# A fused attention and mixture-of-experts block on 8 cores: the first three gates of tile 0 by tanh instead of Silu, the Silu table loaded one step later, the shared scale moved behind the shared down projection, and four engine orders rewritten

## The chip, the cores and the metric

The kernel runs on the 8 cores of one Trainium2 chip. Each core computes one of the 8 batch entries by itself; no core talks to another. The metric is the device time in microseconds of the slowest core. Each core has five engines that run their own instruction lists in order and meet only at semaphores: TensorE (PE: matmuls and transposes), VectorE (DVE), ScalarE (ACT), GpSimd (POOL) and SyncE (SP, which only issues DMAs here).

## The reference, cut to what matters

For one batch entry, `x` is 256 tokens by 128 features. The block is a cross attention with 16 heads of 8 features, a residual, and a mixture of experts with 16 routed experts of 64 features and one shared expert of 128:

```
x = x + attn(layernorm(x), ctx)            # 16 heads, softmax over 256 keys
h = layernorm(x)
s = sigmoid(h @ router.T);  pick 4 of 16 experts out of the 2 best of 4 groups
w = s[picked] / sum(s[picked]) * 2.5
routed = sum_e w[e] * (silu(h @ gate_e.T) * (h @ up_e.T)) @ down_e.T
shared =              (silu(h @ gate_s.T) * (h @ up_s.T)) @ down_s.T
out = x + routed + shared
```

All 16 experts are computed for all tokens; the weight of one that was not picked is zero.

## The kernel before, in words

The 256 tokens are two tiles of 128 (`t` = 0, 1). Attention is cut into 16 units `u`, eight for each tile: a unit is one row quadrant of two head groups. For every unit the scores are made on PE (`scores`), the maximum is taken on DVE (`maxima`, L920), the maximum is subtracted on POOL (`shift`, L315) or inside the exponential on ACT (`early_exps`, L713), PE transposes the 128x256 scores twice (`turn`, L476), ACT copies or exponentiates them out of PSUM (`keep_prob`, L721 and L723), and PE multiplies them with the values, four units at a time (`weigh`, L497). `keep_o`, `turn_o`, `over_sums`, `turn_back`, `keep_o_t`, `project_o` and `residual` finish the attention of a tile; `variance2`, `centre2` (L977), `rsqrt2` (POOL), `half_rstd`, `turn_x` (PE, L529), `keep_x2` (ACT) and `low_x2` (DVE, L986) normalize it and turn it for the expert part.

The expert part has 10 stages `i`, five for each tile: the shared expert (`i` = 0 and 5, 128 features, with the router in the same matmul), then four stages of four routed experts (256 features). A stage is `gate_up(i)` on PE (three matmuls, high and low parts), the gate's nonlinearity on ACT (`silu`, L760), `hidden(i)` on DVE (gate times up), the weight of the expert (`weigh_hidden`, on POOL or DVE), `turn_hidden(i)` and `keep_hidden(i)` (transposed to `hid_t`), and `project_down(i)` on PE. `gate_up` reads weights split into a high part (`high_weights`, ACT, L747) and a low part (`low_weights`, POOL, L340). The routing is 13 small steps a tile on DVE, `routing(t, 0)` to `routing(t, 12)`; step 9 leaves `e_w`, the experts' weights. The normalization's factor `rstd2` is not applied to the tokens: it enters as the scale of the activations and, for the shared expert, in `hidden` (L1051).

The sigmoid of the router is made from a tanh (`tanh(t)`, L753), which needs no other table on ACT than the exponentials do. Silu needs another one, so `silu_table()` (L773) runs a Silu of one column ahead of the first real one, and the load of the table stands in front of it.

The order on each engine is written out by hand as a list of calls at the end of each engine's block (`half_bias()`, `add_bias()`, `shift(1)` and so on). An engine executes its list in order, so an instruction that waits holds everything behind it. Four PSUM banks hold the results of `gate_up`, so `gate_up(i)` waits for `hidden(i - 4)`; two hold what `turn_hidden` writes, so `turn_hidden(i)` waits for `keep_hidden(i - 2)`.

## Time and profile before

| | us |
|---|---|
| median of 3 runs | 48.45 (48.37 to 48.55) |
| the profiled execution, its own time | 48.37 |
| its span on the slowest core (core 3), first to last instruction | 46.6 |
| spans of the other cores | 45.9 to 46.5 |
| busy in the span: PE / DVE / ACT / POOL | 41.7 / 32.4 / 32.5 / 24.4 |
| granted TensorE clock | 1.0 on all cores |

The time of an execution is the span and 1.8 us around it. Busy shares are averages over very different stretches; what waits for what is read from the chain of waits and from the instructions in order of time. In the timeline a line begins with its start and its duration in us, and DVE and ACT accept the next instruction a little before the one ahead has ended, so the step from one start to the next can be shorter than a duration. Where the answer names a PE, ACT, DVE or POOL in brackets, the engine had been idle for that long, and the name is what it waited for.

### The profile page before, as it was taken

To read this page: it belongs to the slowest core of one execution; us is meant where nothing else is said; L and a number is where in the kernel's file an instruction comes from. 1 tells how busy PE (TensorE), PEld (TensorE's weight loads), DVE (VectorE), ACT (ScalarE), POOL (GpSimd) and SP (SyncE) were. 2 spreads that over 40 slices of the span, in tenths; PEclk is the share of its full clock that TensorE was granted. 3 is DMA by queue.
4 is the path that set the end of the run, shared out by engine and by line. 5 is a ranking of instruction groups with operands and counts; after the bars stand their busy time and mean duration, and the time that the engine had idled before them with its cause. 6 is when DMAs were issued, how large, how long until landed. Compare 5 with 4: busy or idle time off the path is not lost.

```text
span 46.6 us, 1171 instructions; the slowest of 8 cores (45.9 to 46.6 us)
## 1 busy us (share of the span) xinstructions
PE 41.7 (89%) x381; PEld 32.7 (70%) x381; DVE 32.4 (70%) x170; ACT 32.5 (70%) x78; POOL 24.4 (52%) x38
## 2 busy tenths in 40 slices
PE   2999979999999799999998999998899999999800
PEld 1334549776959578878768798874589888899700
DVE  1403954799979959979971821899998999994020
ACT  0561944908998999999879989999457648385000
POOL 3940410700799999799999795003939000560000
PEclk9999999999999999999999999999999999999999
DMA  0087679998930000000000000000000000000102
GB/s 0 0 282 193 45 170 245 237 249 329 380 135 16 0 14 0 0 0 0 0 0 0 14 0 0 7 0 0 0 0 0 14 0 0 0 0 0 56 0 63
DMA packets 1478, 2.85 MB, mean 61 GB/s; under 512 B 176, under 2 KB 960, under 8 KB 1472
## 3 DMA queue, kind: packets, MB, share of 16 engines
q1 hardware_dynamic: 1296, 2.57, 19.9%
q10 hardware_dynamic: 176, 0.20, 1.2%
q8 instruction: 3, 0.05, 0.5%
q14 instruction: 3, 0.02, 0.2%
HBM read 2.65 MB, written 0.13 MB: 60 GB/s over the span
## 4 chain that ended last, share of the span: by engine, by line
PE 52%; DVE 14%; POOL 10%; ACT 8%; DMA 8%; issue 3%; DVEq 0%
PE ps_e L476 13%; DMA x_in<-x 8%; POOL sco L315 7%; PE ps_o L497 7%; PE ps_e L575 5%; DVE sco L920 5%; PE ps_c L593 4%; PE ps_o L593 4%; PE ps_s L554 3%; PE ps_s L558 3%; PE ps_s L555 3%; ACT L773 3%; PE ps_s L457 2%; ACT prob L723 2%; POOL rstd L309 2%
## 5 line engine op out<-in xcount | busy, mean ns | idle before, releaser
L315 POOL TENSOR_TENSOR sco<-sco,mx 128x512 f32<-128x512 f32 x11 | 11.2, 1037 | 3.0 <-DVE mx L920 3.0
L476 PE MATMUL ps_e<-ident,sco 128*128 128x128 f32 x64 | 9.1, 278 | 0.6 <-POOL sco L315 0.3
L476 PEld LDWEIGHTS ps_e<-ident,sco 128*128 128x128 f32 x64 | 6.9, 141 | 1.9 <-issue 0.9
L340 POOL TENSOR_TENSOR gate_up_low<-gate_up_t,gate_up_high 128x512 fp32r<-128x512 f32 (+1 forms) x5 | 5.9, 1182 | 3.6 <-ACT gate_up_high L747 3.6
L723 ACT ACTIVATE prob<-ps_e 128x512 f32<-128x512 f32 x11 | 6.3, 595 | 0.4 <-PE ps_e L476 0.3
L920 DVE CUSTOM_DVE_ANT_0 sco<-ps_s,mid_sb 128x256 f32<-128x256 f32 x16 | 5.8, 419 | 0.8 <-PE ps_s L457 0.8
L920 DVE CUSTOM_DVE_ANT_0 sco<-ps_s,mask_in 128x256 f32<-128x256 f32 x16 | 5.7, 420 | 0.3 <-PE ps_s L457 0.3
L760 ACT ACTIVATE g_act<-ps_s,rstd 128x256 f32<-128x256 f32 (+1 forms) x10 | 4.5, 454 | 1.8 <-PE ps_s L558 1.7
L382 PE MATMUL ps_s<-zeros 128*128 128x512 bf16 (+1 forms) x12 | 4.4, 561 | 0.9 <-POOL zeros L291 0.9
L348 POOL TENSOR_TENSOR hid_w<-hid,e_w 128x256 f32<-128x256 f32 x4 | 2.8, 721 | 4.0 <-DVE e_w L1033 3.9
L497 PE MATMUL ps_o<-prob,v_ext 128*32 128x128 f32 x128 | 4.8, 276 | 0.0
L713 ACT ACTIVATE sco<-sco,mx 128x256 f32<-128x256 f32 x10 | 4.5, 504 | 0.1
L554 PE MATMUL ps_s<-gate_up_high,x_high 128*128 128x512 f32 (+2 forms) x11 | 4.6, 416 | 0.0
L779 ACT COPY hid_t<-ps_e 128x256 f32<-128x256 f32 (+1 forms) x9 | 3.2, 360 | 1.8 <-PE ps_e L575 1.7
L497 PEld LDWEIGHTS ps_o<-prob,v_ext 128*32 128x32 f32 x128 | 3.7, 109 | 0.6 <-issue 0.3
L558 PE MATMUL ps_s<-gate_up_high,x_low 128*128 128x512 f32 (+2 forms) x11 | 3.9, 356 | 0.0
L382 PEld LDWEIGHTS ps_s<-zeros 128*128 128x128 bf16 x12 | 1.6, 144 | 3.2 <-issue 2.2
L555 PE MATMUL ps_s<-gate_up_low,x_high 128*128 128x512 f32 (+2 forms) x11 | 3.9, 353 | 0.0
L575 PE MATMUL ps_e<-ident,hid_w 128*128 128x128 f32 x16 | 3.0, 281 | 0.2 <-DVE hid_w L1079 0.2
L721 ACT COPY prob<-ps_e 128x512 f32<-128x512 f32 x5 | 2.9, 586 | 0.2 <-PE ps_e L476 0.2
L1055 DVE TENSOR_TENSOR hid<-g_act,ps_s 128x256 f32<-128x256 f32 x7 | 2.8, 414 | 0.1
L747 ACT CAST gate_up_high<-gate_up_t 128x512 fp32r<-128x512 f32 (+1 forms) x5 | 2.9, 571 | 0.0
(132 smaller groups left out, 90.6 us busy)
## 6 DMA issues: line engine op xcount, KB each, us to landing
gate_up_t<-w_gate_up SPq DMA_DIRECT2D x1, 768.0 KB, 10.6
down_t<-w_down SPq DMA_DIRECT2D x1, 576.0 KB, 11.5
gate_up_t<-w_gate_up SPq DMA_DIRECT2D x1, 392.0 KB, 8.7
mid_sb<-middle SPq DMA_DIRECT2D x1, 328.5 KB, 6.1
front_sb<-front ACTq DMA_DIRECT2D x1, 192.0 KB, 3.7
x_in<-x SPq DMA_DIRECT2D x1, 128.0 KB, 3.5
mask_in<-mask SPq DMA_DIRECT2D x1, 128.0 KB, 3.4
out<-y_sb SPq DMA_DIRECT2D x2, 64.0 KB, 1.6
```

Source lines behind the costliest of these rows:

```text
L315: nc.gpsimd.tensor_tensor(sco[:, u, at], sco[:, u, at], mx[:, u, at].unsqueeze(2).to_broadcast([P, len(heads), S]), ALU.subtract).then_inc ...
L340: nc.gpsimd.tensor_tensor(gate_up_low[:, cols], gate_up_t[:, cols], gate_up_high[:, cols].bitcast(f32), ALU.subtract).then_inc(weights_low, 1)
L382: nc.tensor.matmul(bank[:, 0:cols], zeros[:].to_broadcast([P, P]), zeros[:].to_broadcast([P, cols]), start=True, stop=True)
L476: last = nc.tensor.transpose(ps_e[u % 2][:, at:at + P], sco[:, u, n, k * P:(k + 1) * P], ident[:])
L497: last = nc.tensor.matmul(ps_o[r * ROWS:(r + 1) * ROWS, n * P:(n + 1) * P], v_ext[:, k, h, :], prob[:, u, n, k, :], start=(k == 0), stop=( ...
L554: nc.tensor.matmul(out, x2_high[:, t, :], gate_up_high[:, cols], start=True, stop=False)
L555: nc.tensor.matmul(out, x2_high[:, t, :], gate_up_low[:, cols], start=False, stop=False)
L558: last = nc.tensor.matmul(out, x2_low[:, t, :], gate_up_high[:, cols], start=False, stop=True)
L575: last = nc.tensor.transpose(turn_banks[i % 2][:, m * P:(m + 1) * P], src[:, t, c * P:(c + 1) * P], ident[:])
L713: last = nc.scalar.activation(sco[:, u, n, :], sco[:, u, n, :], ACT.Exp, bias=mx[:, u, n:n + 1], scale=-1.0)
L723: last = nc.scalar.activation(prob[:, u, early:2].rearrange("p n k s -> p (n k s)"), ps_e[u % 2][:, early * S:2 * S], ACT.Exp, scale=-1.0)
L920: nc.vector.tensor_tensor_reduce(out=sco[:, u, n, :], in0=ps_s[u % PER_QUAD][:, n * S:(n + 1) * S], in1=mask_of[tile_of(u)], scale=-1.0, s ...
```

## The change

It has four parts.

1. The gates of stages 0, 1 and 2 are made with `silu(z) = z/2 * (1 + tanh(z/2))`. ACT computes only the tanh of half the gate (`gate_tanh`), a new DVE instruction (`swish`) computes (tanh + 1) times the gate from PSUM, and `hidden` multiplies by the up part and by half of `rstd2`. So `hidden(1)` and `hidden(2)` are now instructions with a scalar operand, as `hidden(0)` was, and there are three more instructions on DVE.
2. `gate_tanh(0)` stands ahead of `silu_table()` on ACT; the other two stand behind it.
3. The factor `rstd2` of the shared expert moves out of `hidden(5)`, which becomes a plain product, and out of `hidden(0)`, which keeps only what the second gate factor needs. It is applied in `add_shared(t)`, behind the shared down projection.
4. The orders of PE, ACT, DVE and POOL are rewritten.

```diff
+TANH_STAGES = 3
...
+            def gate_tanh(i):
+                t, p = divmod(i, PARTS)
+                act.wait_ge(gate_up_done, i + 1)
+                if p == 0:
+                    act.wait_ge(half_ready, t + 1)
+                nc.scalar.activation(g_act[:, t, features_of(p)], gate_of(i), ACT.Tanh, scale=rstd2_half[:, t:t + 1]).then_inc(silu_done, 1)
...
+            def swish(i):
+                t, p = divmod(i, PARTS)
+                gates = g_act[:, t, features_of(p)]
+                dve.wait_ge(silu_done, i + 1)
+                if p == 0:
+                    dve.wait_ge(r_tanh_ready, t + 1)
+                nc.vector.scalar_tensor_tensor(out=gates, in0=gates, scalar=1.0, in1=gate_of(i), op0=ALU.add, op1=ALU.mult)\
+                    .then_inc(swished[i], 1)
...
             def hidden(i):
-                dve.wait_ge(silu_done, i + 1)
-                if p == 0:
-                    dve.wait_ge(r_tanh_ready, t + 1)
-                    last = nc.vector.scalar_tensor_tensor(out=hid_of, in0=up_of(i), scalar=rstd2[:, t:t + 1], in1=gates,
+                if i < TANH_STAGES:
+                    dve.wait_ge(swished[i], 1)
+                    last = nc.vector.scalar_tensor_tensor(out=hid_of, in0=up_of(i), scalar=rstd2_half[:, t:t + 1], in1=gates,
                                                           op0=ALU.mult, op1=ALU.mult)
                 else:
+                    dve.wait_ge(silu_done, i + 1)
+                    if p == 0:
+                        dve.wait_ge(r_tanh_ready, t + 1)
                     last = nc.vector.tensor_tensor(hid_of, gates, up_of(i), ALU.mult)
...
             def add_shared(t):
-                nc.vector.tensor_tensor(x1_shared[:, t, :], ps_down[t][0], x1[:, t, :], ALU.add).then_inc(x1_shared_ready, 1)
+                nc.vector.scalar_tensor_tensor(out=x1_shared[:, t, :], in0=ps_down[t][0], scalar=rstd2[:, t:t + 1], in1=x1[:, t, :],
+                                               op0=ALU.mult, op1=ALU.add).then_inc(x1_shared_ready, 1)
...
             tanh(0)
+            gate_tanh(0)
             silu_table()
             keep_o(3)
-            silu(0)
-            silu(1)
             high_weights(4)
-            silu(2)
+            gate_tanh(1)
+            gate_tanh(2)
```

The instructions as they stand on the engines, at the places that matter below. First POOL in the middle of the attention, before; `gate_up_low` is `low_weights`, `sco<-sco,mx` a `shift`:

```order
L329 TENSOR_TENSOR x_bias<-x_in,mid_sb 128x256
L315 TENSOR_TENSOR sco<-sco,mx 128x512 x2
L340 TENSOR_TENSOR gate_up_low<-gate_up_t,gate_up_high 128x272
L315 TENSOR_TENSOR sco<-sco,mx 128x512 x6
L340 TENSOR_TENSOR gate_up_low<-gate_up_t,gate_up_high 128x512
```

The same place now:

```order
L331 TENSOR_TENSOR x_bias<-x_in,mid_sb 128x256
L317 TENSOR_TENSOR sco<-sco,mx 128x512 x6
L342 TENSOR_TENSOR gate_up_low<-gate_up_t,gate_up_high 128x272
L317 TENSOR_TENSOR sco<-sco,mx 128x512 x2
L342 TENSOR_TENSOR gate_up_low<-gate_up_t,gate_up_high 128x512
```

The first `low_weights` has moved behind the shifts of units 3, 5, 6 and 7. On ACT the `high_weights` that feed them have moved back by one place each in the same way, and `high_weights(4)` has moved ahead of the gates of stages 1 and 2.

Second, VectorE behind the router's maximum over groups, before. `g_rep` and `e_pad` are routing steps 5 and 6, `e_max`, `e_rep`, `e_w` and `e_guard` steps 7 to 10; `den` and `o_sb` are `over_sums(3)`; `hid` is `hidden`, `hid_w` is `weigh_hidden(1)`:

```order
L1017 MAX g_max<-g_pad 128x8
L1019 MATCH_REPLACE g_rep<-g_max,g_pad 128x10
L1023 SCALAR_TENSOR_TENSOR e_pad<-g_rep,sc 128x16
L1051 SCALAR_TENSOR_TENSOR hid<-ps_s,rstd,g_act 128x128
L1028 MAX e_max<-e_pad 128x8
L1030 MATCH_REPLACE e_rep<-e_max,e_pad 128x20
L948 RECIPROCAL den<-ps_c 128x8
L950 TENSOR_TENSOR o_sb<-ps_c,den 128x64
L1033 SCALAR_TENSOR_TENSOR e_w,e_sum<-e_rep,sig_rstd 128x16
L1036 TENSOR_SCALAR e_guard<-rstd,e_sum 128x1
L1055 TENSOR_TENSOR hid<-g_act,ps_s 128x256 x2
L1079 TENSOR_TENSOR hid_w<-hid,e_w 128x256
```

The same place now; `g_act<-g_act,ps_s` is the new `swish`:

```order
L1060 SCALAR_TENSOR_TENSOR g_act<-g_act,ps_s 128x128
L1029 MATCH_REPLACE g_rep<-g_max,g_pad 128x10
L1070 SCALAR_TENSOR_TENSOR hid<-ps_s,rstd_half,g_act 128x128
L1033 SCALAR_TENSOR_TENSOR e_pad<-g_rep,sc 128x16
L1038 MAX e_max<-e_pad 128x8
L958 RECIPROCAL den<-ps_c 128x8
L960 TENSOR_TENSOR o_sb<-ps_c,den 128x64
L1060 SCALAR_TENSOR_TENSOR g_act<-g_act,ps_s 128x256
L1040 MATCH_REPLACE e_rep<-e_max,e_pad 128x20
L1070 SCALAR_TENSOR_TENSOR hid<-ps_s,rstd_half,g_act 128x256
L1043 SCALAR_TENSOR_TENSOR e_w,e_sum<-e_rep,sig_rstd 128x16
L1060 SCALAR_TENSOR_TENSOR g_act<-g_act,ps_s 128x256
```

`e_guard` and `hidden(2)` have left this place for later ones, and three `swish` have come in; `weigh_hidden(1)` is the row behind the last one shown.

Third, TensorE around `turn_x(1)` (`ps_c<-ident,xc`) and the first stage of tile 1 (the three 128x272 matmuls, `gate_up(5)`), before:

```order
L529 MATMUL ps_c<-ident,xc 128x128
L575 MATMUL ps_e<-ident,hid_w 128x128 x2
L593 MATMUL ps_o<-down_t,hid_t 128x128 x2
L554 MATMUL ps_s<-gate_up_high,x_high 128x272
L555 MATMUL ps_s<-gate_up_low,x_high 128x272
L558 MATMUL ps_s<-gate_up_high,x_low 128x272
```

and now:

```order
L531 MATMUL ps_c<-ident,xc 128x128
L595 MATMUL ps_o<-down_t,hid_t 128x128 x2
L556 MATMUL ps_s<-gate_up_high,x_high 128x272
L557 MATMUL ps_s<-gate_up_low,x_high 128x272
L560 MATMUL ps_s<-gate_up_high,x_low 128x272
```

`turn_hidden(2)` (`ps_e<-ident,hid_w`) no longer stands between them: it has moved behind `gate_up(6)`. `gate_up(4)` has moved ahead of `turn_hidden(1)`.

## Rows read from the trace of the kernel before

**Rows 1.** The page's fourth part: shares of the chain that ended last.
```profile
PE 52%; DVE 14%; POOL 10%; ACT 8%; DMA 8%; issue 3%; DVEq 0%
```

**Rows 2.** Busy time by stretch: stretch, its length, then each engine's busy us (instructions).
```profile
12.00:28.00 16.00, 15.29 (x205) 12.69 (x205) 12.54 (x66) 15.19 (x36) 15.42 (x16) 1.00 0.08 31
...
30.10:34.00 3.90, 3.47 (x19) 2.43 (x18) 3.66 (x21) 2.91 (x9) 1.83 (x2) 1.00 0.00 0
34.00:36.00 2.00, 2.00 (x16) 1.82 (x15) 1.72 (x8) 1.46 (x5) 1.21 (x3) 1.00 0.00 0
36.00:42.00 6.00, 6.00 (x44) 5.36 (x43) 5.77 (x33) 3.73 (x11) 1.59 (x3) 1.00 0.01 3
```

**Rows 3.** The chain in order of time: start, us, what.
```profile
13.95 0.73 POOL gate_up_low L340
...
33.12 0.63 DVE hid_w L1079
```

**Rows 4.** POOL in order of time: start, duration, line, operation.
```profile
18.96 2.04 POOL L315 TENSOR_TENSOR sco<-sco,mx 128x512 f32<-128x512 f32 x2 [0.29 <-DVE mx L920]
...
25.44 1.04 POOL L315 TENSOR_TENSOR sco<-sco,mx 128x512 f32<-128x512 f32 x1
...
32.17 1.28 POOL L340 TENSOR_TENSOR gate_up_low<-gate_up_t,gate_up_high 128x512 fp32r<-128x512 f32 x1 [3.57 <-ACT gate_up_high L747]
...
33.40 0.80 POOL L348 TENSOR_TENSOR hid_w<-hid,e_w 128x256 f32<-128x256 f32 x1
...
35.55 0.61 POOL L348 TENSOR_TENSOR hid_w<-hid,e_w 128x256 f32<-128x256 f32 x1
```

**Rows 5.** ACT in order of time.
```profile
15.00 1.06 ACT L723 ACTIVATE prob<-ps_e 128x512 f32<-128x512 f32 x2
...
23.84 0.60 ACT L723 ACTIVATE prob<-ps_e 128x512 f32<-128x512 f32 x1 [0.31 <-PE ps_e L476]
...
28.66 0.29 ACT L753 ACTIVATE r_tanh<-ps_s,rstd_half 128x16 f32<-128x16 f32 x1
28.97 1.28 ACT L773 ACT_TABLE_LOAD   x1
...
30.37 0.35 ACT L729 COPY o_raw<-ps_o 128x256 f32<-128x256 f32 x1
...
31.48 0.61 ACT L747 CAST gate_up_high<-gate_up_t 128x512 fp32r<-128x512 f32 x1
```

**Rows 6.** PE (matmuls) and PEld (weight loads) in order of time.
```profile
15.74 1.10 PE L476 MATMUL ps_e<-ident,sco 128*128 128x128 f32 x8 [0.30 <-POOL sco L315]
...
27.06 1.04 PE L476 MATMUL ps_e<-ident,sco 128*128 128x128 f32 x8
...
34.99 0.27 PE L529 MATMUL ps_c<-ident,xc 128*128 128x128 f32 x1
...
35.70 0.36 PE L554 MATMUL ps_s<-gate_up_high,x_high 128*128 128x272 f32 x1
...
40.51 0.20 PEld L575 LDWEIGHTS ps_e<-ident,hid_w 128*128 128x128 f32 x2 [0.16 <-DVE hid_w L1079]
```

**Rows 7.** DVE in order of time.
```profile
28.98 0.17 DVE L1000 TENSOR_SCALAR sig<-r_tanh 128x16 f32<-128x16 f32 x1 [1.02 <-ACT r_tanh L753]
...
31.03 0.35 DVE L1051 SCALAR_TENSOR_TENSOR hid<-ps_s,rstd,g_act 128x128 f32<-128x128 f32 x1
31.30 0.17 DVE L1028 MAX8 e_max<-e_pad 128x8 f32<-128x20 f32 x1
...
32.24 0.21 DVE L1036 TENSOR_SCALAR e_guard<-rstd,e_sum 128x1 f32<-128x1 f32 x1
32.37 0.74 DVE L1055 TENSOR_TENSOR hid<-g_act,ps_s 128x256 f32<-128x256 f32 x2
33.03 0.70 DVE L1079 TENSOR_TENSOR hid_w<-hid,e_w 128x256 f32<-128x256 f32 x1
...
34.51 0.29 DVE L977 TENSOR_SCALAR xc<-x,mv 128x128 f32<-128x128 f32 x1
...
36.42 0.42 DVE L1079 TENSOR_TENSOR hid_w<-hid,e_w 128x256 f32<-128x256 f32 x1
```

More of the change, by code:

```diff
@@ L809, in _ @@
             keep_prob(6)
+            high_weights(2)
             keep_prob(7)
+            early_exps(12)
+            keep_prob(8)
+            keep_o(1)
             high_weights(3)
-            early_exps(12)
-            keep_o(1)
-            keep_prob(8)
             keep_prob(9)
@@ L1157, in _ @@
             variance2(1, 1)
+            variance2(1, 2)
             centre2(1)
-            variance2(1, 2)
             add_shared(0)
+            hidden(2)
+            half_rstd(1)
+            low_x2(1)
             hidden(3)
-            low_x2(1)
             hidden(4)
-            half_rstd(1)
             weigh_hidden(4)
```

75 lines of the change are left out of this document (38 added, 37 removed).

## The prediction, made before the changed kernel ran

> **What bounds the kernel now.** I read the chain of waits first, then the busy time by stretch, then the timelines of the engines around each edit. The chain lies on TensorE for half of the span [rows 1], but by stretch there are three kernels. From 12 to 28 us, the attention of both tiles, PE, ACT and POOL are busy for 15.3, 15.2 and 15.4 of 16 us [rows 2]: nothing there is worth more than the 0.6 to 0.8 us for which each was idle. From 30.1 to 34 PE is idle for 0.43 us and VectorE works 3.66 of 3.9: here the routing, the first gates and the normalization of tile 1 meet, and PE waits for `hid_w` of stage 1 (the chain has that instruction at 33.12) [rows 2, 3]. From 34 on PE never stops (2.00 of 2, 6.00 of 6) [rows 2]; VectorE is at 5.77 of 6 in the same stretch, 0.23 us from being the bound. So the end moves only with what is done ahead of about 35 us, or if VectorE's additions push PE off its feet later.
>
> **The change, part by part.** All starts are those of the profiled execution.
>
> *1. The middle of the attention.* The chain has `low_weights(0)` with 0.73 us at 13.95, between the second and third shift [rows 3]; PE stood 0.30 us for POOL ahead of 15.74 [rows 6]. With it gone from there the third shift ends at 14.96, and `turn(3)` waits next for its PSUM bank, which `keep_prob(1)` frees: it is the first of the two in [rows 5] at 15.00, each 0.60 long, so 15.60. That gives 0.15 us, not 0.73. Later ACT stood 0.31 us for PE ahead of 23.84 [rows 5]; `turn(8)` ahead of `weigh(1)` brings that transpose and the next one forward, and `high_weights(3)` falls into the hole. Together 0.46. POOL does not gain with them: its total is the same, `low_weights(0)` fills the 0.29 us for which it stood ahead of 18.96, and its last shift still ends at 25.44 + 1.04 = 26.48 [rows 4]. The transposes that need it run at 27.06 [rows 6], so POOL allows 0.58. I take **−0.45 us**, between −0.58 (POOL) and 0; a loss of up to 0.3 can be had too, if the hole at 23.84 doesn't open where the 0.61 us `high_weights(3)` now stands. `half_bias` now ends near 28.6 and the routing needs it: the routing starts at 28.60 instead of 28.53 (28.98 − 0.45): **+0.07**.
>
> *2. ACT around the table.* `gate_tanh(0)` takes one step of 0.3 us (tanh to load is 0.31) [rows 5] ahead of the load. The load is as long as before and stands in the same row of work; so `keep_o(3)`, at 30.37, comes at 30.37 − 0.45 + 0.3 = 30.2. In return the gates of stages 0 and 1 are no longer ahead of `high_weights(4)`: it starts near 30.5 instead of 31.48, and POOL's `low_weights(4)` near 31.15 instead of 32.17 [rows 4, 5]. `gate_up(4)` can then fill PE's hole ahead of `turn_hidden(1)`. The three tanh cost ACT what three Silu did; nothing on ACT after 30 is a bound (2.91 of 3.9 busy) [rows 2].
>
> *3. VectorE from the router's tanh to `centre2(1)`.* It takes 34.51 − 28.98 = 5.53 us before [rows 7]. Steps are start to start. A `swish` of 128 columns is like `hidden(0)`: 31.30 − 31.03 = 0.27. One of 256 columns is not in the trace. The plain product of that width steps (33.03 − 32.37) / 2 = 0.33, and twice the narrow one would be 0.54; I take 0.40, near the first, since only the scalar operand is new. So +0.27 + 2 × 0.40 for the `swish`, +0.07 for `hidden(1)`, −0.33 for `hidden(2)` and −0.13 for `e_guard` (32.24 to 32.37), which move behind: +0.68. Against it: the small routing steps depend on one another, and an instruction put between two of them runs where VectorE waited; laid out one by one this saves 0.33. Then `weigh_hidden(1)`: it took 0.70 us at 33.03 and 0.42 at 36.42 [rows 7]. The long one lay beside POOL's `low_weights(4)`, which ended at 32.17 + 1.28 = 33.45, and ended itself 0.28 later [rows 4]. Now POOL is through by 32.4, so −0.29. `variance2(1, 2)` ahead of `centre2(1)` costs 0.09. Sum **+0.15**; with the three wide new steps at 0.33 or 0.54 each, −0.06 or +0.57.
>
> That place is where the Trainium skill bears: "SBUF — State Buffer", sections "SBUF: two separate sides" and "Who interferes with whom", says that VectorE and GpSimd share one pair of ports under an exclusive lock, and that a VectorE tensor_tensor with both inputs in SBUF contends with a GpSimd instruction that reads SBUF. By that rule the 0.70 is a wait for POOL, and the trace agrees with it (0.28 us after POOL's end). It also says where the changed order may meet POOL again, which is a rival below.
>
> *4. `turn_x(1)` and behind it.* `centre2(1)` then starts at 34.51 − 0.45 + 0.07 + 0.15 = 34.28 and ends 0.29 later; PE is free by 34.1 and waits. `turn_x(1)` starts at 34.60 instead of 34.99 [rows 6]: −0.39. Before, 0.71 us lay from there to `gate_up(5)` at 35.70 [rows 6], filled by two more jobs; now `turn_hidden(2)` is not among them, and `gate_up(5)` waits for `x2_low(1)`, behind `add_shared(0)`, `hidden(2)` and `half_rstd(1)` on VectorE (0.27, 0.40 and 0.09). The 0.22 us of `turn_hidden(2)` are owed later, and two pairs of `gate_up` that ran back to back are broken up, 0.1 in all. From there PE is full: +0.24 of −0.39. What is left is **−0.15**.
>
> *5. VectorE and POOL once more.* `weigh_hidden(4)` on VectorE now comes at about 36.1, while POOL does `weigh_hidden(3)` behind `weigh_hidden(2)` (0.61 each, from 35.3) [rows 4]; before, POOL was done by 35.55 + 0.61 = 36.16 and VectorE started at 36.42 [rows 4, 7]. As at 33.03, VectorE loses about 0.25, and it has little slack up to `weigh_hidden(6)`, which PE already waited for (0.16 us at 40.51) [rows 6]: **+0.1**, between 0 and +0.25.
>
> *6. The rest at nothing.* The first 12 us: the stores of keys and queries are shuffled, but the first scores wait for the last query projection on PE in either order. `add_shared` with a scalar (+0.07 twice) and `hidden(5)` without (−0.07) lie in step 4 and behind it, hidden by PE. The last instruction on the chain waits for PE's last `project_down`, with no edit after it.
>
> **Sum.** −0.45 in the middle is worth −0.39 at `turn_x(1)`, −0.15 behind `gate_up(5)` and −0.05 at the end: 48.37 − 0.05 = 48.32. The profiled execution is 0.08 under the median of 48.45, so the median comes to about 48.4; I write **48.35**, since some of the dependent waits in step 3 may be filled better than I laid them out. Its own range is 48.1 to 48.6. The measurement tells a difference of about 0.5%, 0.24 us, so this is no change.
>
> **The rivals.**
> - *VectorE hides its additions* (faster). For: nearly every routing step waits for the one before, and I counted only those next to a new instruction as filled; PE's 0.43 us of idle time from 30.1 to 34 [rows 2] is what the new order of `gate_up(4)` aims at. Against: VectorE is busy 94% there. If the whole 0.45 of the middle and half of PE's 0.43 arrive, 48.45 − 0.65 = 47.8.
> - *VectorE meets POOL* (slower). Its place is routing step 8, `match_replace`, and step 9, which makes `e_w`: both read two operands from SBUF, and fall at 31.9 and 32.4, while POOL's `low_weights(4)` now runs from 31.15 to about 32.4. Before, it started at 32.17, just behind them [rows 4]. If these small instructions wait for POOL as `weigh_hidden(1)` did, VectorE loses 0.45, `turn_x(1)` comes at 35.05, and with step 5 in full the end is later by −0.15 + 0.45 + 0.2 = +0.5: 48.9. It decides from the point at which `low_weights(4)` starts ahead of `e_w`. For: the 0.70. Against: nothing small lies beside a reading POOL instruction in this trace with a lengthened duration. The lock in the skill's page named above would make exactly this happen, if it holds for these forms too; its words name tensor_tensor.
> - *ACT sets the pace* (the change doesn't do what it says). The load is not hidden: `keep_o(3)` is only moved behind one more instruction, and through `turn_o(3)` and `over_sums(3)` the normalization of tile 1 hangs on it. Then −0.45 + 0.3 is all that is left, 48.45 − 0.15 to −0.25: 48.2. Against: VectorE arrives at `over_sums(3)` at about the same time.
>
> **How the numbers follow.** My forecast 0.38, VectorE hides it 0.27, VectorE meets POOL 0.25, ACT sets the pace 0.10. Faster by over 0.5% means under 48.21: 0.06 of the forecast, 0.26 and 0.05 of the others, 0.37. Slower means over 48.69: 0.02 of the forecast and 0.25, 0.27. Within: 0.36. The range is 47.75 to 48.9: the faster case at 47.8 and the slower at 48.9 are its ends.
>
> **What would show it.** In the profile after: `turn(3)` at about 15.6 and the router's tanh at about 28.2 (step 1; at 28.6 it is wrong); the table load right behind the second tanh, `keep_o(3)` at 30.2 and `low_weights(4)` near 31.15 (step 2); the wide `swish` at 0.40 from start to start, `weigh_hidden(1)` at 0.42 and `centre2(1)` at 34.3 (step 3); PE idle about 0.5 us ahead of `turn_x(1)` at 34.6 (step 4); `weigh_hidden(4)` near 0.7 long (step 5). A `match_replace` of 0.5 us or more beside POOL's `low_weights(4)` means the slower rival; no idle time of PE at all between 30 and 36 means the faster one. If the tanh comes at 28.2 and the time is still over 48.7 without a long VectorE instruction, my picture of the tail is wrong.

## The result, and the profile after

The changed kernel took 48.84 us (median of 20 runs, 48.51 to 49.14) and the kernel before 48.54 us on the same chip (20 runs): a ratio of 1.0067, with a 95% interval of 1.0044 to 1.0090. It is slower by 0.3 us, about two thirds of a per cent. The forecast was 48.35 us and no change, with 0.27 for slower; the time lies inside the stated range, and its direction was the least likely of the three.

The page of the changed kernel, its busy times and its chain, beside [rows 1]:

```profile
span 47.0 us, 1174 instructions; the slowest of 8 cores (46.1 to 47.0 us)
PE 42.7 (91%) x381; PEld 32.9 (70%) x381; DVE 33.2 (71%) x173; ACT 32.8 (70%) x78; POOL 24.2 (52%) x38
PE 60%; DVE 19%; DMA 9%; ACT 3%; issue 2%; ACTq 1%; DVEq 0%
```

VectorE has 0.8 us more work than before (32.4), and its share of the chain has risen from 14% to 19%. The same stretches as [rows 2], with the same columns:

```profile
12.00:28.00 16.00, 15.46 (x205) 12.56 (x204) 12.54 (x66) 15.24 (x36) 15.44 (x16) 1.00 0.05 17
30.10:34.00 3.90, 3.86 (x22) 2.61 (x19) 3.67 (x21) 2.83 (x8) 1.29 (x1) 1.00 0.00 0
34.00:36.00 2.00, 1.77 (x13) 1.33 (x11) 1.89 (x10) 1.39 (x4) 0.90 (x2) 1.00 0.00 0
36.00:42.00 6.00, 6.00 (x44) 5.26 (x43) 5.74 (x32) 3.77 (x12) 2.33 (x4) 1.00 0.01 3
```

PE's hole of 0.43 us between 30.1 and 34 has closed to 0.04, as the new place of `gate_up(4)` intended, and a hole of 0.23 has opened between 34 and 36, where PE was full before. From 36 on PE's busy time is full in both; matmul records overlap, so a short wait can lie hidden in it, and one does (see the rest of the tail). The chain says who holds PE there (start, us, what):

```profile
31.21 0.45 PE ps_c L517 x2
...
31.92 0.22 DVE o_sb L960
32.15 0.36 DVE g_act L1060
32.51 0.15 DVE e_rep L1040
32.66 0.39 DVE hid L1070
33.05 0.09 DVE e_w L1043 x2
33.14 0.06 DVE g_act L1060
33.20 0.19 issue
33.39 0.42 DVE hid_w L1102
33.81 0.21 DVE x L969
...
34.74 0.20 DVE xc L987
34.95 0.04 issue
34.99 0.33 PE ps_c L531
```

Two of the three new `swish` (`g_act`) stand on the chain, and with them all of VectorE's work up to `centre2(1)` (`xc`). `turn_x(1)` (PE `ps_c`, L531) starts at 34.99, the very time of before [rows 6].

To compare kernels I use one table throughout. It is worked out from the traces: the median over the 8 cores of each event's start, in us from the same core's first maximum on VectorE, so that a late first DMA drops out. "Weighing" is `weigh_hidden` on VectorE, and d its duration.

| | router's tanh | `centre2(1)` | `turn_x(1)` | `gate_up(5)` | weighing 1, d | weighing 4, d | last result | ratio to before |
|---|---|---|---|---|---|---|---|---|
| before | 19.31 | 25.16 | 25.64 | 26.36 | 0.70 | 0.42 | 34.90 | 1 |
| after | 19.42 | 25.32 | 25.65 | 26.44 | 0.42 | 0.61 | 35.27 | 1.0067 |

The last result is 0.37 us later; the timed runs say 0.3, and their interval (0.2 to 0.4) takes that in. Without the change the first maximum starts at 9.35 on core 3, with it at 9.34, so starts on that core can be compared as they stand.

### The profile page after: what moved, and what is told of

It is laid out like the page before. It is cut to its first block, busy times and chain, and to the rows that moved or that the text cites. A ratio compares the mean times of both kernels' runs of the same rounds, so it can differ in the third digit from the quotient of the medians.

```text
span 47.0 us, 1174 instructions; the slowest of 8 cores (46.1 to 47.0 us)
## 1 busy us (share of the span) xinstructions
PE 42.7 (91%) x381; PEld 32.9 (70%) x381; DVE 33.2 (71%) x173; ACT 32.8 (70%) x78; POOL 24.2 (52%) x38
## 4 chain that ended last, share of the span: by engine, by line
PE 60%; DVE 19%; DMA 9%; ACT 3%; issue 2%; ACTq 1%; DVEq 0%
PE ps_e L478 14%; PE ps_o L499 10%; DMA bias_in<-bias 9%; DVE sco L930 7%; PE ps_c L595 4%; PE ps_o L595 4%; PE ps_e L577 4%; PE ps_s L556 4%; PE ps_s L459 4%; PE ps_s L557 3%; PE ps_s L560 3%; PE ps_c L517 3%; ACT sco L715 2%; DVE k_pack L914 1%; PE ps_c L531 1%
## 5 line engine op out<-in xcount | busy, mean ns | idle before, releaser
L762 ACT ACTIVATE g_act<-ps_s,rstd 128x256 f32<-128x256 f32 (+1 forms) x7 | 3.2, 460 | 1.4 <-PE ps_s L560 1.4
L595 PE MATMUL ps_o<-down_t,hid_t 128*128 128x128 f32 x18 | 2.9, 279 | 0.0
L395 PE MATMUL ps_e<-front_sb,wk_strips 128*128 128x256 f32 x8 | 2.9, 456 | 0.0
```

Of the source, the lines that this page charges most:

```text
L595: last = nc.tensor.matmul(ps_down[t][min(p, 1)], hid_t[:, t, c, :], down_t[:, c, :], start=(c < 2), stop=(c == 0 or c == NC - 1))
```

## The experiments

Theory after the result: the new order of the attention brought nothing, or cost something, instead of 0.45; the rest of the change costs about what the prediction's steps add up to. The rivals: VectorE meets POOL; ACT sets the pace by `keep_o(3)`; the tail is wrong and the middle is right. Every kernel was timed in 5 rounds beside the kernel before.

| kernel | router's tanh | `centre2(1)` | `turn_x(1)` | `gate_up(5)` | weighing 1, d | weighing 4, d | last result | ratio to before |
|---|---|---|---|---|---|---|---|---|
| e1, the attention's orders alone | 19.42 | 25.28 | 25.75 | 26.47 | 0.70 | 0.42 | 35.02 | 1.0014 (0.9988 to 1.0041) |
| e2, all but these | 19.31 | 25.20 | 25.53 | 26.32 | 0.42 | 0.61 | 35.15 | 1.0047 (1.0028 to 1.0067) |
| e3, computation in before's orders | 19.31 | 27.19 | 27.84 | 28.88 | 0.41 | 0.42 | 37.48 | 1.0673 (1.0627 to 1.0719) |
| e4, after's orders, computation of before | 19.43 | 25.13 | 25.46 | 26.23 | 0.42 | 0.61 | 35.14 | 1.0021 (0.9999 to 1.0042) |
| e5, after, weighing 4 later | 19.42 | 25.30 | 25.64 | 26.43 | 0.42 | 0.42 | 35.12 | 1.0025 (1.0002 to 1.0048) |
| e6, after, `hidden(2)` early | 19.42 | 25.84 | 26.17 | 26.96 | 0.41 | 0.61 | 35.78 | 1.0175 (1.0147 to 1.0202) |
| e7, after, first gate behind the table | 19.42 | 25.32 | 25.66 | 26.44 | 0.42 | 0.61 | 35.27 | 1.0065 (1.0041 to 1.0089) |
| e8, before, `gate_up(4)` early | 19.31 | 25.17 | 25.51 | 26.49 | 0.70 | 0.42 | 34.99 | 1.0016 (0.9987 to 1.0045) |
| e9, before, `turn(8)` first | 19.42 | 25.27 | 25.75 | 26.46 | 0.70 | 0.42 | 35.00 | 1.0012 (0.9983 to 1.0041) |
| e10, before, `low_weights(0)` later | 19.31 | 25.17 | 25.64 | 26.35 | 0.70 | 0.42 | 34.89 | 0.9997 (0.9970 to 1.0023) |
| e11, e3 without the meeting | 19.31 | 26.23 | 26.71 | 27.43 | 0.41 | 0.42 | 35.90 | 1.0179 (1.0139 to 1.0219) |
| e12, before, weights 4 in halves, `turn_hidden(0)` early | 19.31 | 25.01 | 25.35 | 26.14 | 0.42 | 0.42 | 34.66 | 0.9972 (0.9939 to 1.0005) |
| e13, e2, weighing 4 later | 19.31 | 25.20 | 25.54 | 26.32 | 0.42 | 0.42 | 35.03 | 1.0016 (0.9992 to 1.0040) |
| e14, e13, shared expert early | 19.30 | 25.30 | 25.64 | 26.41 | 0.42 | 0.42 | 35.12 | 1.0056 (1.0023 to 1.0089) |
| e15, e12, `project_down(0)` and `gate_up(4)` early | 19.30 | 25.00 | 25.34 | 26.32 | 0.42 | 0.42 | 34.86 | 1.0046 (1.0021 to 1.0071) |
| e16, e12, high part whole | 19.30 | 25.02 | 25.49 | 26.21 | 0.42 | 0.42 | 34.75 | 1.0017 (0.9988 to 1.0046) |
| e17, e12, low part whole | 19.30 | 25.06 | 25.53 | 26.25 | 0.60 | 0.42 | 34.79 | 0.9981 (0.9955 to 1.0007) |
| e18, e12, three memsets on VectorE | 19.30 | 25.00 | 25.35 | 26.14 | 0.42 | 0.42 | 34.66 | 0.9948 (0.9920 to 0.9975) |

Where intervals overlap I argue from the starts in the traces: within one kernel the 8 cores' last results agree to 0.06 us (before: 34.88 to 34.90); only in e3 do they not (36.85 to 38.33).

### The two halves

e1 takes the kernel before and gives it the new orders up to the router: POOL's `low_weights(0)` and `half_bias`, ACT's `high_weights`, PE's `turn(8)`, and with them the smaller swaps ahead of the first scores and around `keep_o(2)`. e2 is the changed kernel with before's orders there.

> The kernel before with the changed orders of the attention alone (all four engines up to the router's first tanh; half_bias in its new place); gates, scale and the order of the expert part are those of before. Theory (orders of the middle cost): the router's tanh starts near 28.76 us instead of 28.66, because turn_back(0) waits for over_sums(1), which keep_o(1) behind keep_prob(8) makes late; the end comes 0.1 us later, ratio about 1.002. Rival (the prediction's step 1 holds and something else eats it in the whole kernel): tanh near 28.2, ratio 0.992. Rival 2 (the middle is neutral, all of the loss is the tail's): tanh at 28.66, ratio 1.000.

> The changed kernel with the attention's orders of before (half_bias first on POOL as before). Theory: the tanh is back at 28.66, the last result starts 0.1 us earlier than in the changed kernel but still 0.25 later than before: ratio to before about 1.005. Rival (the tail is neutral): ratio 1.000.

e1 puts the tanh and everything behind it 0.11 us later, e2 the last result 0.25. Together 0.12 + 0.25 = 0.37, which is the whole change: the two halves add up, and each costs. There is no gain in the middle for a later stage to lose.

### The middle: what lost 0.11

```diff
 e9 (PE; ACT's keep_prob(8) and VectorE's over_sums(0) follow in the same way)
+            turn(8)
             weigh(1, range(PER_QUAD))
-            turn(8)
 e10 (POOL)
-            low_weights(0)
             shift(3), shift(5), shift(6), shift(7)
+            low_weights(0)
```

> The kernel before with one part of the changed attention order: turn(8) ahead of weigh(1) on TensorE, with keep_prob(8) ahead of keep_o(1) on ScalarE and over_sums(0) one unit earlier on VectorE. Theory (this swap is what makes the attention 0.12 us longer: keep_o(1), turn_o(1), over_sums(1), turn_back(0) and keep_o_t(0) come later in turn, and keep_prob(11) waits behind keep_o_t(0)): from the first maximum to the router's tanh 19.42 us instead of 19.31, ratio about 1.002. Rival (the loss of the middle comes from the moved weight splits instead): 19.31.

> The kernel before with low_weights(0) behind shift(7) on GpSimd, alone: the edit on which the prediction's step 1 rested. Theory (turn(3) waits for its bank, which keep_prob(1) frees at 15.6, and the two are nearly tied): turn(3) starts 0.03 us earlier and nothing after it moves, tanh 19.31 us behind the first maximum, ratio 1.000. Rival (the prediction): 0.15 us earlier.

e10 changes nothing (34.89 for 34.90). e9 loses 0.11 at the tanh, all that e1 loses. For e10 the reason stands in the changed kernel's own timeline, at the third and fourth transposes of the attention (start, duration, engine, line, operation, what was waited for), with ACT beside it:

```profile
15.71 1.11 PE L478 MATMUL ps_e<-ident,sco 128*128 128x128 f32 x8 [0.29 <-ACT prob L725]
```

```profile
15.00 1.06 ACT L725 ACTIVATE prob<-ps_e 128x512 f32<-128x512 f32 x2
```

Before, PE stood 0.30 us there for POOL and began at 15.74 [rows 6]. Now POOL is early, PE stands 0.29 us for ACT's exponential, and begins at 15.71. The second wait lay right under the first: ACT's instruction ends at about 15.6 and PE starts a good 0.1 behind it. I had counted the end at 15.60 and left that step out, so 0.15 was forecast and 0.03 was there; nothing of the 0.03 reaches the tanh.

For e9, PE of the changed kernel, and VectorE of it:

```profile
22.89 0.44 PE L517 MATMUL ps_c<-ident,o_raw 128*128 128x128 f32 x2
23.16 0.60 PE L478 MATMUL ps_e<-ident,sco 128*128 128x128 f32 x4
23.89 0.33 PE L523 MATMUL ps_c<-ident,o_sb 128*128 128x128 f32 x1
...
25.43 0.63 PE L478 MATMUL ps_e<-ident,sco 128*128 128x128 f32 x4
```

```profile
23.36 0.21 DVE L958 RECIPROCAL den<-ps_c 128x8 f32<-128x8 f32 x1 [0.26 <-PE ps_c L517]
```

`turn(8)` ahead of `weigh(1)` delays `weigh(1)` by half a microsecond, and with it `keep_o(1)` (22.46), `turn_o(1)` (22.89) and `over_sums(1)`, for which VectorE now stands 0.26 us. PE's `turn_back(0)` (L523) waits for that: 23.89 instead of 23.64 in the kernel before. The transposes behind it on PE's list are 0.25 later for it; the hole of ACT at 23.84 is gone [rows 5], as forecast, which gives 0.15 back, and the last transposes of the stretch begin at 25.43 instead of 25.33. The hole was filled and the work was not early, since the hole's place was set by PE, and PE lost elsewhere.

### VectorE, POOL and the shared port

```diff
 e3: after's gates, swish(i) directly ahead of hidden(i), before's orders
 e11, on top of it (ACT): high_weights(4) behind the gates of stages 1 and 2
-            high_weights(4)
             gate_tanh(2)
+            high_weights(4)
 e5, on top of after (VectorE): weigh_hidden(4) behind the second max of the routing of tile 1
```

> The changed computation (tanh gates with swish for stages 0 to 2, shared scale behind the down projection) in the orders of before: the three tanh stand where the three Silu stood, all behind the table load, and each swish right ahead of its hidden. Theory (VectorE is nearly the bound behind the tanh, so its additions count in full): 0.27 + 0.33 + 0.33 us of swish and 0.07 for each scalar form come on top ahead of centre2(1), less 0.29 if weigh_hidden(1) no longer meets GpSimd: centre2(1) at 35.2 to 35.4 instead of 34.51, ratio 1.010 to 1.015. Rival (TensorE sets the end, VectorE's additions hide): ratio 1.000 to 1.003.

> As e3 (the changed computation in the orders of before), but high_weights(4) on ScalarE behind the third tanh gate, so that GpSimd's low_weights(4) starts after VectorE has made e_w. 
> The changed kernel with one VectorE instruction moved: weigh_hidden(4) behind the first two routing steps of tile 1, so that GpSimd's weigh_hidden(3) has ended when it starts. Theory (it waits for GpSimd, but TensorE sets the end from gate_up(5) on): it takes 0.42 us instead of 0.61, VectorE gains 0.1 to 0.2 us, and the time stays that of the changed kernel, ratio to before 1.006 +- 0.002. Rival (the prediction's step 5: VectorE's delay reaches the end through weigh_hidden(6)): 0.15 us faster than the changed kernel, ratio 1.003.

> The changed orders on all engines, but the computation of before: Silu for all gates (the first one behind keep_o(3), so behind its table), no swish, the shared scale in hidden. Theory (the new order is what costs: turn_hidden(2) and hidden(2) late, broken pairs of gate_up): with 0.9 us less on VectorE the normalization of tile 1 comes some 0.5 us earlier, and the end is near that of before, 0.995 to 1.000; the part that remains over before's best is the order's. Rival (the order is good and only VectorE's additions spoil it): ratio 0.990 or less.

e3 is 6.7% slower, where 1.0 to 1.5% was expected. Its VectorE and its POOL, on core 2:

```profile
31.44 0.16 DVE L1040 MATCH_REPLACE8 e_rep<-e_max,e_pad 128x20 f32<-128x20 f32 x1
...
31.89 1.12 DVE L1043 SCALAR_TENSOR_TENSOR e_w<-e_rep,sig_rstd 128x16 f32<-128x16 f32 x1
```

```profile
31.71 1.27 POOL L342 TENSOR_TENSOR gate_up_low<-gate_up_t,gate_up_high 128x512 fp32r<-128x512 f32 x1 [3.57 <-ACT gate_up_high L749]
```

An instruction over 16 columns that takes 0.17 us everywhere else took 1.12 us, and ended at 33.01, just behind POOL's 31.71 + 1.27 = 32.98. In e11 POOL's instruction starts later and `e_w` takes 0.17 again; the last result is at 35.90, where the cores of e3 with an undisturbed clock have it at 36.86: 0.96 us for a lengthening of 0.95. (The table's 37.48, and e3's time, are drawn up by the four cores whose TensorE clock fell as well; see the last section.) In e4 `e_w` takes 0.46 beside the last third of POOL's instruction. So the slower rival's mechanism is real and its price was set too low: not 0.45 but 0.95 (e3). In the changed kernel it does not act on `e_w`. The three rows:

```profile
32.49 0.16 DVE L1040 MATCH_REPLACE8 e_rep<-e_max,e_pad 128x20 f32<-128x20 f32 x1
...
32.97 0.17 DVE L1043 SCALAR_TENSOR_TENSOR e_w<-e_rep,sig_rstd 128x16 f32<-128x16 f32 x1
```

```profile
31.76 1.29 POOL L342 TENSOR_TENSOR gate_up_low<-gate_up_t,gate_up_high 128x512 fp32r<-128x512 f32 x1 [2.99 <-ACT gate_up_high L749]
```

`match_replace` lies in the middle of POOL's instruction and is not lengthened: it has one tensor from SBUF, not two. `e_w` starts 0.08 us ahead of POOL's end and escapes by that much; e4, whose VectorE arrives earlier, does not. The Trainium skill's rule in "SBUF — State Buffer", section "Who interferes with whom", is that a DVE instruction with two SBUF inputs contends with a GpSimd instruction that reads SBUF, and that the later one blocks until the other ends. These traces agree, with 1.12 and 0.46 for 0.17; the prediction narrowed the rule to tensor_tensor when it weighed it, and the rule is by inputs.

The same happens at `weigh_hidden(4)`. After, VectorE and POOL:

```profile
36.64 0.61 DVE L1102 TENSOR_TENSOR hid_w<-hid,e_w 128x256 f32<-128x256 f32 x1
```

```profile
35.67 1.30 POOL L350 TENSOR_TENSOR hid_w<-hid,e_w 128x256 f32<-128x256 f32 x2 [0.28 <-DVE hid L1070]
```

POOL's second weighing ends at 36.97, VectorE's ends 0.28 later, as at 33.03 in the kernel before [rows 4, 7]. e5 puts VectorE's behind the routing's second max: it takes 0.42, and the last result comes 0.15 us earlier (35.12 for 35.27). That 0.15 is real: a delay of VectorE at 36.6 reached the end, as the rival on record said and my theory (TensorE sets the end) did not. e13 does the same without the changed middle and gets 0.12.

e4 takes the new computation away and keeps the new orders. `centre2(1)` is only 0.03 us earlier than before instead of the expected 0.5, and the last result is at 35.14, 0.24 later than before (ratio 1.0021 for 0.995 to 1.000). So the orders alone cost 0.24, 0.11 of it in the middle, where the whole change costs 0.37; `e_w` (0.46) and weighing 4 (0.61) both meet POOL there. The rival, that only VectorE's additions spoil a good order, falls.

### ACT's list, and `hidden(2)`

```diff
 e7 (ACT)
-            gate_tanh(0)
             silu_table()
             keep_o(3)
+            gate_tanh(0)
```

> The changed kernel with gate_tanh(0) behind the table load and keep_o(3), where Silu stood before; swish(0) and hidden(0) on VectorE move back by one or two routing steps each. Theory (ahead of the load it only delays keep_o(3), turn_o(3) and with them the normalization of tile 1, by its 0.39 us): keep_o(3) at 30.4 instead of 30.8, TensorE gets turn_o(3) 0.3 us earlier, centre2(1) 0 to 0.3 us earlier; faster than the changed kernel by 0.1 to 0.3 us, ratio to before 1.000 to 1.005. Rival (what the change says: gate 0 ahead of the load gives VectorE work early): slower than the changed kernel, ratio 1.008 or more.

> The changed kernel with stage 2 back in the place that it had before: hidden(2) right behind swish(2) on VectorE, weigh_hidden(2) ahead of rsqrt2(1) on GpSimd, turn_hidden(2) right behind turn_x(1) on TensorE, keep_hidden(2) behind silu(4) on ScalarE. Theory (the loss of the tail is TensorE standing still between turn_x(1) and gate_up(5), because turn_hidden(2) has left that place): TensorE has no idle time there, but centre2(1) comes 0.40 us later, so turn_x(1) at 35.4 and the end within 0.15 us of the changed kernel's: ratio 1.004 to 1.009. Rival (leaving hidden(2) ahead is simply better): ratio 1.000 to 1.003.

In the changed kernel the load and what follows on ACT:

```profile
28.76 0.30 ACT L755 ACTIVATE r_tanh<-ps_s,rstd_half 128x16 f32<-128x16 f32 x1
...
29.40 1.28 ACT L783 ACT_TABLE_LOAD   x1
30.69 0.20 ACT L783 ACTIVATE idle<-idle 128x1 f32<-128x1 f32 x1
30.80 0.35 ACT L731 COPY o_raw<-ps_o 128x256 f32<-128x256 f32 x1
```

`keep_o(3)` is at 30.80 instead of 30.37 [rows 5]. e7 brings it back by 0.33 us and the last result stays at 35.27, so ACT does not set the pace by `keep_o(3)`: that rival falls, and neither the gain that I expected of e7 nor the loss of its rival came. The load behind the first gate brings nothing for the same reason; both orders of ACT reach the end alike.

e6 moves `hidden(2)` and `turn_hidden(2)` back to where they stood. `centre2(1)` comes 0.52 us later and the last result 0.51: here VectorE's time ahead of `centre2(1)` goes one to one to the end, and moving `hidden(2)` out of it (the prediction counted −0.33) is what keeps the change from costing twice as much. I had expected 0.40 and a ratio of 1.004 to 1.009. The theory on record falls too: with `turn_hidden(2)` back behind `turn_x(1)`, PE still waits 0.47 us ahead of `turn_x(1)`, for VectorE. In e11 the new computation in before's orders costs 1.00 us at the last result without any meeting: three `swish` and dearer products, all in VectorE's bounding stretch. The new orders win back most of it.

### The rest of the tail

> Before's order of the attention, the changed tail, and VectorE's weighing of gates 4 behind the second max of the routing instead of ahead of it, so that it no longer lies beside GpSimd's weighing of gates 3. If the meeting costs 0.15 us and the rest of the tail 0.10, the last result comes 0.10 us later than before, counted from the first maximum on VectorE (34.90 before, so 35.00), and the time is 0.2% above before (ratio 1.002). Rival: the meeting's price falls away only with the changed middle; then the last result stays at 35.15 and the ratio at 1.0047.

> As the run with weighing 4 later, and TensorE's down projection of the shared expert ahead of gate and up 4 and VectorE's add of the shared expert between the two variance steps of tile 1. Theory: the tail's last 0.10 us is TensorE's wait of 0.24 us for that add, behind which expert 1's down projection stands; with the add earlier the last result comes 0.10 us sooner than in that run (34.90) and the ratio is 1.000. Rival: the centred rows of tile 1 are 0.1 us later for it, and TensorE waits there instead; then the last result is where it was, 35.00.

> The kernel before with one edit on TensorE: gate_up(4) ahead of turn_hidden(1). It stood still there for 0.4 us waiting for hid_w of stage 1 (33.79), while low_weights(4), which gate_up(4) needs, had ended at 33.45. Theory: turn_x(1) 0.1 to 0.15 us earlier, the end 0.1 us earlier, ratio 0.998. Rival (what stands behind turn_hidden(1), namely the first down projection and with it add_shared(0) and project_down(1), comes late in turn): ratio 1.000 to 1.003.

e13 is at 35.03: `turn_x(1)` 0.10 us earlier than before, `gate_up(5)` 0.04 earlier, and the end still 0.13 later. So 0.17 is lost behind `gate_up(5)`. It is tempting to book it as work that PE owes there, `turn_hidden(2)` (0.22), which stood ahead of `gate_up(5)` and now stands behind it. The starts say otherwise. Before, and after, at `weigh_hidden(6)` on VectorE and at the weights of `turn_hidden(6)` on PE, which need it (before, that row of PE is the 40.51 of [rows 6]):

```profile
40.04 0.41 DVE L1079 TENSOR_TENSOR hid_w<-hid,e_w 128x256 f32<-128x256 f32 x1
```

```profile
40.41 0.42 DVE L1102 TENSOR_TENSOR hid_w<-hid,e_w 128x256 f32<-128x256 f32 x1
40.88 0.20 PEld L577 LDWEIGHTS ps_e<-ident,hid_w 128*128 128x128 f32 x2
```

PE begins 0.05 us behind VectorE's end, before and after, in e13 and in e6; and from there to the last result it is 3.72 us in all four. `weigh_hidden(6)` ends at 31.11 in the table's time before, at 31.25 in e13 and at 31.49 after: +0.14 and +0.38, where the last result has +0.13 and +0.37. So the end hangs on VectorE's list up to `weigh_hidden(6)`, in which VectorE of e13 stands idle for 0.1 us in the last 3.5, and which now holds `e_guard` (0.12) too. PE's owed work lies just under it: without VectorE's wait, PE could have begun `turn_hidden(6)` 0.05 earlier in e13 and 0.12 earlier before. e6 agrees: there `turn_hidden(2)` is ahead of `gate_up(5)` again, and from `gate_up(5)` to the last result it is still 8.82 us, in the changed kernel 8.83. No run takes `e_guard` alone back, so its share is argued and not shown. I had suspected PE's wait for `add_shared(0)` as well. After, PE, VectorE and ACT:

```profile
34.99 0.33 PE L531 MATMUL ps_c<-ident,xc 128*128 128x128 f32 x1 [0.20 <-DVE xc L987]
35.34 0.68 PE L595 MATMUL ps_o<-down_t,hid_t 128*128 128x128 f32 x4
35.78 0.37 PE L556 MATMUL ps_s<-gate_up_high,x_high 128*128 128x272 f32 x1
```

```profile
34.66 0.28 DVE L987 TENSOR_SCALAR xc<-x,mv 128x128 f32<-128x128 f32 x1
34.85 0.35 DVE L1114 SCALAR_TENSOR_TENSOR x_shared<-ps_o,rstd,x 128x128 f32<-128x128 f32 x1
```

```profile
35.36 0.27 ACT L744 CAST x_high<-ps_c 128x128 fp32r<-128x128 f32 x1
```

`project_down(1)` at 35.34 follows `add_shared(0)`, which ends at 35.20. e14 moves that add 0.6 us forward, and nothing is won: `centre2(1)` is 0.10 later, the wait ahead of `turn_x(1)` grows by it, and the end is 0.09 later. `project_down(1)` does start sooner behind `turn_x(1)` (0.17 for 0.35), but `gate_up(5)` does not (0.78 for 0.79): it then waits for ACT's cast (`keep_x2(1)`), whose end it follows by 0.14. The rival on record had the mechanism, VectorE's order as the bound; it expected the end where it was, not 0.09 later.

### A version that beats both

e12 starts from the kernel before. `high_weights(4)` and `low_weights(4)` are done in halves of 256 columns, POOL's second half waits until `e_w` is made, and `turn_hidden(0)` stands ahead of `turn_back(1)` on PE.

```diff
             low_weights(4)
+            low_weights(5)          # the second half of 4; it waits for routing step 9
...
+            turn_hidden(0)
             turn_back(1)
-            turn_hidden(0)
```

> A version meant to beat both: the kernel before with high_weights(4) and low_weights(4) each cut into two halves of 256 columns. The first half is done on GpSimd ahead of e_w, the second waits for e_w and ends before weigh_hidden(1), so VectorE never waits for GpSimd; turn_hidden(0) stands ahead of turn_back(1) on TensorE, in its pause. Theory: weigh_hidden(1) takes 0.42 instead of 0.70 us, centre2(1) comes 0.1 to 0.3 us earlier and the end 0.1 to 0.25, ratio 0.995 to 0.998. Rival (project_o(1) sets the normalization's start anyway, and the two extra instructions cost as much): 1.000 or more.

POOL's two halves in e12 on core 3:

```profile
30.89 0.74 POOL L346 TENSOR_TENSOR gate_up_low<-gate_up_t,gate_up_high 128x256 fp32r<-128x256 f32 x1 [2.78 <-ACT gate_up_high L758]
31.87 0.74 POOL L346 TENSOR_TENSOR gate_up_low<-gate_up_t,gate_up_high 128x256 fp32r<-128x256 f32 x1 [0.25 <-DVE e_w L1045]
```

The second is over at 32.61; VectorE's `weigh_hidden(1)` starts at 32.55 and takes 0.42 instead of 0.70. `turn_x(1)` comes 0.29 us earlier than before and the last result 0.24. Not all of it is POOL's: e17 below, with POOL's instruction whole and a weighing 1 of 0.60, still has its last result 0.11 earlier, from ACT's halves and `turn_hidden(0)` together. But the ratio is 0.9972 with an interval that touches 1, half of what 0.24 us are worth. An execution's own time less its longest span says why: 1.80 us in the kernel before, 2.05 in e12 (medians; e12's 12 runs lie between 2.01 and 2.14). Every other kernel up to e14 has 1.78 to 1.83. e12 has one instruction more on ACT and one more on POOL.

> As the kernel that splits gate and up weights 4, but ScalarE makes the high part in one instruction, and only GpSimd's low part is in two. In the two split kernels the time outside the span (an execution's own time less its longest span) was 2.02 to 2.05 us instead of 1.80. Theory: the additional instruction on ScalarE is what costs it; then this kernel shows 1.80 outside the span. Rival: the additional one on GpSimd costs it; then 2.04 here. The span should be near that of before, as the first half starts 0.25 us later than in the split kernel.

> The counterpart: the high part in two instructions on ScalarE, the low part in one on GpSimd. If ScalarE's additional instruction costs the time outside the span, it is 2.04 here; if GpSimd's does, 1.80. The span is near that of before, since GpSimd's instruction lies beside weighing 1 again (0.70).

> The kernel that splits gate and up weights 4, with three memsets of the biases' constants moved from GpSimd to VectorE, which stands idle at the start of the program. Theory: the 0.24 us outside the span belong to GpSimd's number of instructions (39 instead of 38 counted as busy); with 36 they are gone, 1.80 us outside the span, and the whole gain of the split arrives: ratio 0.993 to 0.995. Rival: they belong to the split instructions themselves; then 2.04 outside the span, and the ratio stays at 0.997.

```diff
 e18, on top of e12: from POOL's list to VectorE's, with the wait
-            nc.gpsimd.memset(bias_split[:].bitcast(f32), 0.0).then_inc(bias_const, 1)
-            nc.gpsimd.memset(bias_scale[:], 1.0).then_inc(bias_const, 1)
-            nc.gpsimd.memset(bias_scale[0:2 * GROUPS], scale).then_inc(bias_const, 1)
```

Outside the span e16 (POOL's halves only) has 2.04 us, e17 (ACT's halves only) 1.80, and e18, with 36 busy instructions on POOL instead of 39, 1.79. So it was POOL's list, and not the splitting: e18 has both instructions split and pays nothing. e18's last result is at 34.66 as in e12, and now the timed runs agree: 48.27 us to 48.53 of before, ratio 0.9948 (0.9920 to 0.9975). It beats the kernel before beyond its interval, and the changed kernel by more. From its page:

```profile
span 46.4 us, 1174 instructions; the slowest of 8 cores (45.8 to 46.4 us)
PE 41.8 (90%) x381; PEld 32.7 (70%) x381; DVE 32.4 (70%) x173; ACT 32.5 (70%) x79; POOL 24.4 (53%) x36
```

> The kernel that splits gate and up weights 4 in halves, and in it gate and up 4 and the shared down projection ahead of the turn of hidden 1. Theory: the centred rows of tile 1 bound the turn, so the time is that of the split kernel or up to 0.05 us less (last result 34.61 to 34.66, ratio 0.996 to 0.998). Rival: as with gate and up 4 moved in the kernel before, the add of the shared expert comes 0.2 us later and the last result 0.1 us later (34.76).

e15 adds to e12 the early `gate_up(4)`, which the change has too, and with it `project_down(0)`, both ahead of `turn_hidden(1)`. It loses 0.20 of the 0.24 at the last result, more than its rival's 0.10. e8, `gate_up(4)` alone on the kernel before, has `turn_x(1)` 0.13 earlier as its theory said, and loses 0.09 at the end as its rival said. (e15's ratio is above 1 by the 0.22 outside the span.) In e15 `turn_x(1)` is as early as in e12, and `gate_up(5)` is 0.18 later. On ACT of e15, core 3:

```profile
34.50 0.37 ACT L790 COPY hid_t<-ps_e 128x256 f32<-128x256 f32 x1 [1.57 <-PE ps_e L582]
34.77 0.48 ACT L771 ACTIVATE g_act<-ps_s,rstd 128x256 f32<-128x256 f32 x1
35.14 0.27 ACT L749 CAST x_high<-ps_c 128x128 fp32r<-128x128 f32 x1
```

ACT waits 1.57 us for `turn_hidden(1)`, which PE does only behind `gate_up(4)`; behind it stands a gate, and behind that `keep_x2(1)`, on which `gate_up(5)` rests. That cast starts 0.58 behind `turn_x(1)` (34.56), in e12 0.35. Filling PE's hole has moved the wait into ACT's list. The same acts in e8 (0.52, before 0.31) and, small, in the changed kernel: 35.36 is 0.37 behind its `turn_x(1)`.

## Why the prediction was wrong, step by step

In the table's terms, forecast and measured, both relative to before:

| term | forecast | measured |
|---|---|---|
| up to the router's tanh (step 1) | −0.45 | +0.11 |
| tanh to `centre2(1)` (steps 1 and 3) | +0.22 | +0.05 |
| `centre2(1)` to `turn_x(1)` (step 4) | −0.16 | −0.15 |
| `turn_x(1)` to `gate_up(5)` (step 4) | +0.24 | +0.07 |
| `gate_up(5)` to the last result (step 5) | +0.10 | +0.29 |
| sum | −0.05 | +0.37 |

- **Step 1 failed**, and is the cause of the miss: 0.56 of error where the whole came out 0.42 above the forecast. "0.15 at `turn(3)`" was 0.03, because the hop from ACT's end to PE's start was left out; "`turn(8)` ahead of `weigh(1)` brings that transpose and the next one forward" looked at PE's transposes alone, and not at `weigh(1)`, which the move pushes back, with `keep_o`, `turn_o`, `over_sums` and `turn_back` hanging on it (e9). The two idle times had been added up as if each were a gain. My "tanh at 28.2, at 28.6 it is wrong" was the right test: it came at 28.76. The other end that the step named, a loss of up to 0.3, was for ACT's hole; the loss came by PE's list.
- **`half_bias` +0.07**: did not appear. The routing starts 0.33 us behind the tanh, before 0.32.
- **Step 2** had the right order and late times: `keep_o(3)` at 30.80 for 30.2, `low_weights(4)` at 31.76 for 31.15. Both are the forecast plus step 1's error of 0.56, within 0.05. Its "nothing on ACT after 30 is a bound" held for `keep_o(3)` (e7) and not for the cast `keep_x2(1)`: that stands behind a gate and starts 0.06 later behind `turn_x(1)` than before, which is most of the +0.07 up to `gate_up(5)`.
- **Step 3** was right within its range, +0.04 for +0.15 (5.57 us from the routing's start to `centre2(1)`, before 5.53), partly by luck. A wide `swish` steps in 0.33 (32.09 to 32.42 on core 3), the low end, not 0.40; the narrow one in 0.19, not 0.27; `hidden(1)` in 0.40 as said; `weigh_hidden(1)` took 0.42 instead of 0.70. So the `swish` cost 0.22 less than counted, and, by difference, the filled waits between routing steps saved about 0.2 and not 0.33.
- **Step 4** held in its first half: PE waits ahead of `turn_x(1)`. Its second half failed, and the near agreement of the last two rows (together 0.34 forecast, 0.36 measured) is luck. The terms that it names, 0.22 and 0.1, add up to 0.32 and not to the 0.24 that it uses. Both are PE's work, and the 0.29 behind `gate_up(5)` is VectorE's: 0.12 to 0.15 the meeting at `weigh_hidden(4)` (e13, e5), the rest its list up to `weigh_hidden(6)`, by the starts in the traces. "From 34 on PE never stops" was read from busy times; the wait of 0.16 at 40.51, which step 5 quotes, shows VectorE as the bound there already before.
- **Step 5** had the right mechanism, place and path, up to `weigh_hidden(6)`; taken alone it is worth 0.15 (e5), inside 0 to 0.25.
- **The rivals.** "VectorE hides it" did not come: filling the waits between the dependent routing steps saved less than was counted. "VectorE meets POOL" did not act at its place, since POOL's instruction and VectorE's `e_w` both came 0.6 us late and missed each other by 0.08; e3 and e4 show what it does when they don't. "ACT sets the pace" by `keep_o(3)` is refuted by e7.

Put the measured +0.11 in place of −0.45 + 0.07 and leave all other steps as they stood: −0.05 + 0.38 + 0.11 = +0.44. Measured is +0.37. The rest of the sum came out near, by terms that were partly wrong and cancelled (steps 3 and 4); the range ought to have given the loss in the middle more than a half sentence.

## What to carry to other kernels

An idle time names one wait; before booking it as a gain, read when the next thing needed for that instruction is ready, hop included, and for every instruction that is moved forward on an engine's list name the one that is pushed back and who hangs on it. Where VectorE bounds, its microseconds go one to one into the end, so more work on it to spare another engine has to be hidden, not only reordered. Keep VectorE instructions with two inputs from SBUF, even the smallest, from starting beside a long GpSimd instruction that reads SBUF, by cutting that one in pieces of which the second waits; and where a gain in the trace doesn't reach the clock, look at the time outside the span.
